# Rows turned back by transposes, probabilities scaled ahead of their transposes, a new order, and two adjacency blocks from ScalarE's queue

**Profiler page.** The page is one execution under the profiler, slowest core; times in us unless marked ns, Lnnn a source line. Parts: engine busy times, 40 slices in busy tenths (PEclk is TensorE's granted clock), DMA queues, the critical chain, the costliest instruction groups (busy, mean ns, idle before and its releaser), DMA issues.

```text
span 109.5 us, 1894 instructions; the slowest of 8 cores (109.1 to 109.5 us)
## 1 busy us (share of the span) xinstructions
PE 98.4 (90%) x639; PEld 69.4 (63%) x639; DVE 70.0 (64%) x244; ACT 52.8 (48%) x115; POOL 49.6 (45%) x73
## 2 busy tenths in 40 slices
PE   4999999999989799999999999999994999993760
PEld 1356667576744539869769899997652796652420
DVE  0677865231871886889199993723999877937611
ACT  4021636210022589996999996338684624110010
POOL 4025899899940392706689400001956006421300
PEclk9999999999999999999999999999999999999588
DMA  3999920000000000000000000000000000000001
GB/s 80 199 239 333 316 92 6 3 0 0 0 6 0 0 0 0 3 0 3 0 6 0 0 0 0 0 9 0 0 0 0 0 0 6 0 0 0 24 24 48
DMA packets 2457, 3.82 MB, mean 35 GB/s; under 512 B 272, under 2 KB 1296, under 8 KB 2448
## 3 DMA queue, kind: packets, MB, share of 16 engines
q1 hardware_dynamic: 2016, 3.45, 11.3%
q10 hardware_dynamic: 432, 0.26, 0.8%
HBM read 3.44 MB, written 0.26 MB: 34 GB/s over the span
## 4 chain that ended last, share of the span: by engine, by line
PE 68%; DVE 14%; DMA 7%; issue 3%; SPq 3%; POOL 1%; ACT 1%; DVEq 0%
PE banks_g L844 15%; PE banks_g L973 11%; DMA a_nat_g<-adj 7%; PE banks_g L959 6%; PE banks_g L936 4%; PE banks_g L876 3%; PE banks_g L912 3%; PE banks_g L920 3%; PE banks_g L816 3%; PE banks_g L905 2%; DVE stats_g L607 2%; SPq L355 2%; PE banks_g L792 2%; PE banks_g L829 2%; DVE probs_g L703 2%
## 5 line engine op out<-in xcount | busy, mean ns | idle before, releaser
L381 POOL TENSOR_TENSOR rstd_g<-vareps_g,nhalf 128x2 f32<-128x2 f32 x16 | 11.2, 703 | 26.3 <-DVE vareps_g L623 26.3
L692 DVE TENSOR_TENSOR banks_g<-banks_g,a_nat_g 128x512 f32<-128x512 f32 x16 | 11.1, 693 | 3.2 <-PE banks_g L942 3.1
L546 ACT ACTIVATE probs_g<-probs_g,negmax_g 128x512 f32<-128x512 f32 x16 | 11.6, 728 | 2.8 <-DVE negmax_g L703 2.8
L442 POOL TENSOR_TENSOR k_lo_g<-k_t_g,k_hi_g 128x512 fp32r<-128x512 f32 x4 | 5.1, 1277 | 16.3 <-ACT k_hi_g L525 16.2
L711 DVE TENSOR_TENSOR pt_lo_g<-banks_g,pt_hi_g 128x512 fp32r<-128x512 f32 x16 | 10.7, 680 | 1.8 <-ACT pt_hi_g L553 1.7
L844 PE MATMUL banks_g<-at_g,u_g 128*64 128x256 f32 x96 | 11.6, 384 | 0.0
L703 DVE CUSTOM_DVE_ANT_0 probs_g<-banks_g,gate_g 128x512 f32<-128x512 f32 x16 | 10.9, 684 | 0.3
L553 ACT ACTIVATE pt_hi_g<-banks_g 128x512 fp32r<-128x512 f32 x16 | 9.5, 605 | 1.7 <-PE banks_g L959 1.6
L778 PE MATMUL banks_g<-ones_row,ones_bf 128*128 128x512 bf16 x27 | 8.5, 481 | 1.4 <-POOL ones_row L369 1.4
L973 PE MATMUL banks_g<-pt_hi_g,v_hi_g 128*128 128x256 f32 x32 | 9.7, 303 | 0.0
L959 PE MATMUL banks_g<-ident,probs_g 128*128 128x128 f32 x64 | 9.4, 274 | 0.3 <-DVE pt_lo_g L711 0.2
(11 more groups left out here) (106 smaller groups left out, 222.1 us busy)
## 6 DMA issues: line engine op xcount, KB each, us to landing
a_nat_g<-adj SPq DMA_DIRECT2D x8, 256.0 KB, 6.8
square<-w_square SPq DMA_DIRECT2D x1, 800.0 KB, 9.3
x_in_g<-x SPq DMA_DIRECT2D x2, 128.0 KB, 4.8
tall<-w_tall SPq DMA_DIRECT2D x1, 131.5 KB, 8.0
orders<-w_cheb ACTq DMA_DIRECT2D x1, 128.0 KB, 3.1
out<-x_out_g SPq DMA_DIRECT2D x2, 64.0 KB, 1.7
out<-x_out_g ACTq DMA_DIRECT2D x2, 64.0 KB, 1.7
```

The source lines that it names most:

```text
L381: gp.tensor_tensor(g.rstd[:, r], g.vareps[:, r], nhalf[:, 0:ROWS], ALU.pow).then_inc(g.rstd_done, 1)
L546: sc.activation(g.probs[:, i, :], g.probs[:, i, :], ACT.Exp, bias=g.negmax[:, i:i + 1], scale=-1.0, accum_out=g.total[:, i:i + 1]).then_in ...
L692: ve.tensor_tensor(score_bank(g, i), score_bank(g, i), g.a_nat[:, i, :], ALU.mult)\
```

**Timings so far.**

| what | before |
|---|---|
| time, median of 3 runs (lowest to highest) | 112.19 us (112.04 to 112.49) |
| the profiled execution's own time | 111.32 us |
| its span on the slowest core | 109.5 us (8 cores: 109.1 to 109.5) |
| TensorE (PE) matmul busy | 98.4 us, 90% |
| VectorE (DVE) busy | 70.0 us, 64% |
| ScalarE (ACT) busy | 52.8 us, 48% |
| GpSimd (POOL) busy | 49.6 us, 45% |
| chain that ended last, by engine | PE 68%, DVE 14%, DMA 7%, issue 3%, SPq 3% |
| TensorE's granted clock | 9 tenths or more, but in the last three of 40 slices 5, 8, 8 |

**Reference program.**

```python
h = jnp.maximum(_layernorm(x, axis=-1), 0.0)
x = x + _L0_gnn_ref(h, adj, ...)      # Chebyshev, K = 4, rows scaled by d = rowsum ** -0.5 on both sides
h = jnp.maximum(_layernorm(x, axis=-1), 0.0)
x = x + _L1_gnn_ref(h, adj, ...)      # encoder, two masked attention layers (width 128), MLP
h = jnp.maximum(_layernorm(x, axis=-1), 0.0)
x = x + _L2_gnn_ref(h, adj, ...)      # relu(D (adj + I) D (h @ kernel))
h = jnp.maximum(_layernorm(x, axis=-1), 0.0)
x = x + _L3_gnn_ref(h, adj)           # t = adj @ h; where(t > 0.5, 1, 0)

# one attention layer of _L1_gnn_ref
scores = jnp.einsum('bnd,bmd->bnm', q, k)
att = jax.nn.softmax(scores * mask - NEG * (1.0 - mask), axis=2)
return jnp.einsum('bnm,bmd->bnd', att, v)
```

**Patch.**

- `spread_roots` lays out only the roots of the third layer (four matmuls per graph, eight before) and stands after the Chebyshev layer.
- In the Chebyshev layer ScalarE copies each product (`copy_y`), TensorE turns it back by plain transposes (`turn_back`) into another bank, and VectorE makes the next operand from it with per-row scalars, the squared inverse roots (`square_roots`, GpSimd) and terms that were copied out of PSUM and scaled earlier (`lay_terms`, `lay_x`, `next_term`).
- In attention VectorE inverts each block's total and scales its probabilities (`invert`, `scale_probs`) before they are transposed. `spread_inv`, `copy_inv` and `normalise` are gone; ScalarE copies the product of attention (`take`).
- `busy` has three steps of 3 matmuls for two of 8 and 5.
- ScalarE's queue issues blocks 1 and 3 of g0's adjacency ahead of the Chebyshev weights; SyncE's queue issues the others.
- The order of all four engines is new. At the end, TensorE's order before was `mlp3_1-1 prop4_first-0 prop4-0 prop3_first-1 prop3-1 ... prop4_first-1 prop4-1`; now both graphs' MLPs come first, then both third layers, then both last ones.

The diff, with TensorE's order whole and those of the other engines, the buffers and the registration of steps left out:

```diff
--- before.py
+++ after.py
@@ -29,77 +29,80 @@
 TILES = 2
 EXACT = 2
 WARM_UP = 14
-BUSY = (8, 5)
+BUSY = (3, 3, 3)
...
     "tensor": """
-        turn_a0-0 busy0-0 busy1-0 turn_a1-0 turn_a2-0 ht_cheb_0-0 turn_a0-1 ht_cheb_1-0 turn_a1-1 turn_a3-0
-        cheb_weights-0 spread_roots-0 prop0_first-0 prop0-0 turn_a2-1 ht_cheb_0-1 fold0_0-0 turn_a3-1 fold0_1-0
-        ht_cheb_1-1 prop1_first-0 prop1-0 cheb_weights-1 fold1_0-0 fold1_1-0 spread_roots-1 prop0_first-1
-        prop2_first-0 prop0-1 prop2-0 fold0_0-1 fold0_1-1 fold2_0-0 fold2_1-0 prop1_first-1 prop1-1 fold1_0-1
-        ht_enc_0-0 fold1_1-1 ht_enc_1-0 prop2_first-1 encode-0 prop2-1 keys_0.1-0 fold2_0-1 fold2_1-1
-        keys_1.1-0 queries_0.1-0 queries_1.1-0 scores0.1-0 ht_enc_0-1 ht_enc_1-1 scores1.1-0 encode-1
-        values.1-0 scores2.1-0 turn0.1-0 keys_0.1-1 scores3.1-0 queries_0.1-1 queries_1.1-1 keys_1.1-1
-        turn1.1-0 turn2.1-0 scores0.1-1 scores1.1-1 turn3.1-0 attend_0.1-0 spread_inv.1-0 attend_1.1-0
-        queries_0.2-0 keys_0.2-0 queries_1.2-0 keys_1.2-0 scores2.1-1 turn0.1-1 scores0.2-0 scores1.2-0
-        values.1-1 scores2.2-0 values.2-0 turn1.1-1 scores3.2-0 turn0.2-0 scores3.1-1 turn2.1-1 turn1.2-0
-        attend_0.1-1 turn2.2-0 turn3.2-0 attend_0.2-0 turn3.1-1 spread_inv.2-0 attend_1.2-0 mlp1_first_0-0
-        mlp1_0-0 spread_inv.1-1 attend_1.1-1 keys_0.2-1 mlp1_first_1-0 keys_1.2-1 mlp1_1-0 mlp2_0-0
-        queries_0.2-1 queries_1.2-1 mlp2_1-0 mlp3_0-0 scores0.2-1 mlp3_1-0 scores1.2-1 values.2-1 scores2.2-1
-        turn0.2-1 scores3.2-1 prop3_first-0 turn1.2-1 prop3-0 turn2.2-1 turn3.2-1 fold3_0-0 fold3_1-0
-        attend_0.2-1 spread_inv.2-1 attend_1.2-1 mlp1_first_0-1 mlp1_0-1 mlp1_first_1-1 mlp1_1-1 mlp2_0-1
-        mlp2_1-1 mlp3_0-1 mlp3_1-1 prop4_first-0 prop4-0 prop3_first-1 prop3-1 fold4_0-0 fold4_1-0 fold3_0-1
-        fold3_1-1 prop4_first-1 prop4-1 fold4_0-1 fold4_1-1""".split(),
+        turn_a0-0 busy0-0 turn_a1-0 ht_cheb_0-0 ht_cheb_1-0 busy1-0 turn_a2-0 turn_a3-0 cheb_weights-0
+        turn_a0-1 prop0_first-0 prop0-0 turn_a1-1 ht_cheb_0-1 turn_back0-0 turn_a2-1 prop1_first-0 prop1-0
+        busy2-0 turn_back1-0 ht_cheb_1-1 turn_a3-1 prop2_first-0 prop2-0 cheb_weights-1 turn_back2-0
+        prop0_first-1 prop0-1 turn_back0-1 spread_roots-0 prop1_first-1 prop1-1 ht_enc_0-0 ht_enc_1-0
+        turn_back1-1 encode-0 prop2_first-1 prop2-1 keys_0.1-0 keys_1.1-0 turn_back2-1 queries_0.1-0
+        queries_1.1-0 spread_roots-1 scores0.1-0 scores1.1-0 ht_enc_0-1 ht_enc_1-1 values.1-0 encode-1
+        scores2.1-0 scores3.1-0 keys_0.1-1 queries_0.1-1 queries_1.1-1 keys_1.1-1 turn0.1-0 turn1.1-0
+        scores0.1-1 scores1.1-1 turn2.1-0 attend_0.1-0 turn3.1-0 values.1-1 scores2.1-1 scores3.1-1
+        attend_1.1-0 keys_0.2-0 queries_0.2-0 queries_1.2-0 keys_1.2-0 turn0.1-1 turn1.1-1 scores0.2-0
+        scores1.2-0 values.2-0 scores2.2-0 turn2.1-1 turn3.1-1 attend_0.1-1 scores3.2-0 attend_1.1-1
+        queries_0.2-1 keys_0.2-1 keys_1.2-1 queries_1.2-1 turn0.2-0 turn1.2-0 scores0.2-1 scores1.2-1 turn2.2-0
+        turn3.2-0 attend_0.2-0 scores2.2-1 values.2-1 turn0.2-1 scores3.2-1 mlp1_first_0-0 mlp1_0-0
+        attend_1.2-0 turn1.2-1 mlp1_first_1-0 mlp1_1-0 mlp2_0-0 turn2.2-1 turn3.2-1 attend_0.2-1 mlp2_1-0
+        mlp3_0-0 attend_1.2-1 mlp1_first_0-1 mlp1_0-1 mlp1_first_1-1 mlp1_1-1 mlp2_0-1 mlp3_1-0 mlp2_1-1
+        mlp3_0-1 prop3_first-0 mlp3_1-1 prop3-0 fold3_0-0 fold3_1-0 prop3_first-1 prop3-1 fold3_0-1 fold3_1-1
+        prop4_first-0 prop4-0 prop4_first-1 fold4_0-0 prop4-1 fold4_1-0 fold4_0-1 fold4_1-1""".split(),
...
@@ -352,7 +362,8 @@
             for g in graphs:
                 sp.dma_start(g.x_in[:], x[g.n]).then_inc(g.x_loaded, 16)
                 for i in range(RB):
-                    sp.dma_start(g.a_nat[:, i, :], adj_d[g.n][:, i, :]).then_inc(g.a_loaded[i], 16)
+                    if g.n or i % 2 == 0:
+                        sp.dma_start(g.a_nat[:, i, :], adj_d[g.n][:, i, :]).then_inc(g.a_loaded[i], 16)
             sp.dma_start(tall[:], w_tall).then_inc(tall_in, 16)
             sp.dma_start(square[:], w_square).then_inc(square_in, 16)
             for g in graphs:
...
@@ -392,6 +403,11 @@
                 r = part(h)
                 gp.tensor_tensor(g.dinv[:, r], g.rs[:, r], nhalf[:, 0:ROWS], ALU.pow).then_inc(g.root_done, 1)

+            def square_roots(g):
+
+                pool.wait_ge(g.root_done, PARTS)
+                gp.tensor_tensor(g.d_square[:], g.dinv[:, 0:RB], g.dinv[:, 0:RB], ALU.mult).then_inc(g.squared, 1)
+
             def more_roots(g):

                 pool.wait_ge(g.rowsums, RB)
...
@@ -469,6 +485,8 @@
         @block.scalar
         def _(act):
             sc = nc.scalar
+            for i in range(1, RB, 2):
+                act.dma_start(graphs[0].a_nat[:, i, :], adj_d[0][:, i, :]).then_inc(graphs[0].a_loaded[i], 16)
             act.dma_start(orders[:], w_cheb).then_inc(cheb_in, 16)

             def copy_a(i):
@@ -482,20 +500,18 @@
             def copy_ht(l):
                 def f(g, h):
                     act.wait_ge(g.ht_ready, nth(l, h))
-                    if l:
-
-                        act.wait_ge(g.cheb_ready, 2 * TILES)
                     sc.activation(g.h_t[:, h, :], ht_bank(g, h), ACT.Copy).then_inc(g.ht_copied, 1)
                 return f

             def copy_rows(g):
                 act.wait_ge(g.rows_ready, 1)
-                sc.activation(g.d_rows[:].rearrange("p d n -> p (d n)"), rows_bank(g), ACT.Copy).then_inc(g.rows_copied, 1)
-
-            def copy_y(g):
-
-                act.wait_ge(g.y_ready, PROP_LAST + 1)
-                sc.activation(g.y_t[:].rearrange("p b n -> p (b n)"), y_bank(g), ACT.Copy).then_inc(g.y_copied, 1)
+                sc.activation(g.d_rows[:], rows_bank(g), ACT.Copy).then_inc(g.rows_copied, 1)
+
+            def copy_y(p):
+                def f(g):
+                    act.wait_ge(g.y_ready, p + 1)
+                    sc.activation(g.y_t[:].rearrange("p b n -> p (b n)"), y_bank(g), ACT.Copy).then_inc(g.y_copied, 1)
+                return f

             def encode(g):
                 act.wait_ge(tall_in, 16)
@@ -555,9 +571,11 @@
                         .then_inc(g.pt_high, 1)
                 return f

-            def copy_inv(g, a):
-                act.wait_ge(g.inv_ready, a + 1)
-                sc.activation(g.inv_row[:], inv_bank(g), ACT.Copy).then_inc(g.inv_copied, 1)
+            def take(h):
+                def f(g, a):
...
@@ -658,32 +676,57 @@
                 ve.tensor_scalar(c[2], c[2], 2.0, None, ALU.mult).then_inc(orders_done, 1)
                 ve.tensor_scalar(c[3], c[3], -4.0, None, ALU.mult).then_inc(orders_done, 1)

-            def scale_y(p):
-                def f(g):
-                    dve.wait_ge(g.y_ready, p + 1)
-                    dve.wait_ge(g.rows_copied, 1)
-                    ve.tensor_tensor(g.y_t[:].rearrange("p b n -> p (b n)"), y_bank(g),
-                                     g.d_rows[:, 1 if p == PROP_GCN else 0, :], ALU.mult).then_inc(g.y_copied, 1)
-                return f
-
-            def cheb_term(p):
+            def scale_y(g):
+
+                dve.wait_ge(g.y_ready, PROP_GCN + 1)
+                dve.wait_ge(g.rows_copied, 1)
+                ve.tensor_tensor(g.y_t[:].rearrange("p b n -> p (b n)"), y_bank(g), g.d_rows[:], ALU.mult)\
+                    .then_inc(g.y_copied, 1)
+
+            def first_term(g, h):
+                r = part(h)
+                dve.wait_ge(g.cheb_ready, 2 * TILES)
+                dve.wait_ge(g.root_done, h + 1)
+                ve.tensor_tensor(g.u[:, r, :], term_bank(g, h, K - 1), over_channels(g.dinv[:, r]), ALU.mult)\
+                    .then_inc(g.u_ready, 1)
+
+            def lay_terms(g, h):
+
+                r = part(h)
+                dve.wait_ge(g.cheb_ready, 2 * TILES)
+                dve.wait_ge(g.root_done, h + 1)
+                ve.tensor_tensor(g.low_terms[:, r, :, :].rearrange("p i k c -> p i (k c)"),
+                                 terms(g, h)[:, :, C:3 * C],
+                                 g.dinv[:, r].unsqueeze(2).to_broadcast([P, ROWS, 2 * C]), ALU.mult)\
+                    .then_inc(g.terms_laid, 1)
+
+            def lay_x(g, h):
+                r = part(h)
+                dve.wait_ge(g.cheb_ready, 2 * TILES)
+                dve.wait_ge(g.xb_done, 1)
+                ve.tensor_tensor(g.x_first[:, r, :], term_bank(g, h, 0), g.x_b[:, r, :], ALU.add).then_inc(g.x_laid, 1)
+
+            def turned(g, i):
+                return turned_bank(g)[:, i * C:(i + 1) * C]
+
+            def next_term(p):
                 def f(g, h):

-                    r = part(h)
-                    if p:
-                        dve.wait_ge(g.fold_ready, nth(p - 1, h))
-                    else:
-                        dve.wait_ge(g.cheb_ready, 2 * TILES)
-                        dve.wait_ge(g.root_done, h + 1)
```

(165 more changed lines are left out.)

88 lines of the change are left out of this document (36 added, 52 removed).

**Effect.** Faster: a run takes 5.1% less time than it did.

The changed kernel took 106.4 us (median of 4 runs, 106.24 to 106.80), the kernel before 112.34 us in the same comparison (112.04 to 112.74). The ratio is 0.9485 with a 95% interval of 0.9444 to 0.9525: 5% faster, by 5.9 us. The profiled execution took 106.42 us at a span of 104.6 us on its slowest core; before these were 111.32 and 109.5 us. In some executions of any of these kernels a whole die runs at a lower clock; the ratios and the averages over cores leave these out.

A forecast was written before the change was run, and what follows sets the result against it. The prediction took TensorE's own work in the long middle part to bound the kernel. Its terms, 1.8 + 1.4 - 1.0 + 1.0 + 0.5 = 3.7 us gained, gave about 108.5 us, range 105.6 to 111.6.

The forecast's parts named there:

- TensorE's work falls by 4.7 us, in attention nearly one for one: TensorE: spreadings and identity matmuls taken out, 4.7 us together; in attention this should shorten the time nearly one for one.
- Half of the Chebyshev saving passes, 1.4 us: Chebyshev part: three engines alternate short steps, so only half of TensorE's 2.9 us saving was let through, 1.4 us.
- the earlier blocks bring 0.5 us: Start of the kernel: issuing graph 0's blocks earlier was to gain 0.5 us.
- VectorE's extra work is charged at 1 us: Attention: 16 scalings and 16 reciprocals added on VectorE make each transpose wait for a longer chain, charged 1 us.
- the bound of 0.68: VectorE: a 128x512 pass took 0.68 us, taken as upper bound for a scaling that reads no PSUM.
- The rival of the forecast: Attention and tail: VectorE sets the pace, two chains exposed at lowered clock, near 114.5 us; slower by over 0.5%: 0.11.
- The hole from 80 to 90 us gives back 1 us: Graph 1's second attention, nearly alone: TensorE idled 1.8 us; closer graphs should give back about 1 us.
- I expect no gain there: End: both third layers, then both last ones, expose a normalisation chain again; no gain expected, though the last product took 3.5 us.

**Why the prediction was right, and what it had wrong.**

The forecast was 108.5 us in a range of 105.6 to 111.6, faster with a chance of 0.84; measured were 106.4 us. The direction and the range held; it put the gain at 3.7 us where 5.9 us came. Its sum had no term for TensorE's clock, and that is what is missing: 2.1 us. What came off at full clock was about 3.9 us, close to the 3.7 of the sum, but that closeness is in part luck, as the single terms did not all hold.

**The main cause, outright.** Two things add up. (1) About 2.1 us were TensorE's clock. In the profiled execution of the kernel before, every core lost it after one of two long waits (1.6 and 2.2 us). With matmuls of ones put into those two waits and nothing else changed, the kernel before took 110.4 us instead of 112.5. The changed kernel has no wait of that length after its warm-up; the longest is 1.0 us on the slowest core and 1.2 us on any. (2) About 3.9 us came off at full clock: cores of the kernel before with a granted clock of 0.994 or more had a mean span of 108.0 us (47 core spans in 19 executions), those of the changed kernel 104.15 us (25 in 4). About 1.8 us of this lie ahead of the first attention score, which began at 36.1 us instead of 37.9, and they stay when the scaling is taken out (36.3 us). The rest, behind that score, came only with the scaled probabilities and the new order together, in the placements that were run. With the scaling taken out of the changed kernel it took 111.25 us; with the scaling alone put into the kernel before it took 126.75 us; with the new end of the order alone 113.5 us. No run gives that rest to one of the two.

**TensorE's work falls by 4.7 us, in attention nearly one for one.** Its busy time did fall by 4.5 us, from 98.4 to 93.9, but part of that was not in the sum. The matmuls of ones were busy for 1.0 us less (8.5 to 7.5 us), and the products of the last layer for 1.3 us less (5.4 to 4.1 us), since the last one no longer ran at half clock. With the 4.7 us removed that would be 7.0, so some 2.5 us of busy time came back in other steps, and no run says in which. One for one in attention is not shown either. The attention stretch became 3.2 us shorter, but besides 1.8 us of transposes it lost 24 records of other work to the end, about 3 us (an estimate from their rows in the changed kernel: 1.0, 1.1, 0.5 and 0.6 us). Attention and end together became 3.1 us shorter, of which about 1.2 us are the last product at full clock (in the kernel before it took 3.50 us on the slowest core and 2.27 us on the one core that had full clock there). The transposes of the inverse totals were also more than work: taking the scaling out of the changed kernel cost 4.8 us, because the product of attention then waits for three engines in a row, and 4.0 us of TensorE's waits were for it.

**Half of the Chebyshev saving passes, 1.4 us, and the earlier blocks bring 0.5 us.** The stretch up to the first score became 1.8 us shorter, so the size of the sum of the two is right. The second term does not show: with all blocks from one queue the changed kernel took 106.0 us. The first has another place than the forecast gave it. The first Chebyshev product began at 13.05 us instead of 15.40, with the 1.0 us of root spreading gone from the way to it; from there to the first score the changed kernel took 23.1 us against 22.5, with about 1 us of other work moved in (one adjacency block's transposes, 3 matmuls of ones). So little of the cheaper turning back shows. The Chebyshev part alone was not run on the kernel before, so this is argued from the stretches.

**VectorE's extra work is charged at 1 us.** Nothing near 1 us shows in the changed kernel. A scaling took 0.49 us (median; 0.61 us mean, since two were held up), under the bound of 0.68, and TensorE's idle time in attention rose only from 1.9 to 2.25 us. But this holds only in the new order. The rival of the forecast was that VectorE sets the pace, the clock drops and some 6 us come back. With the scaling put into the old order it came to that and more: 14 us lost, with TensorE waiting 10.1 us for scaled probabilities and a mean clock of 0.94 to 0.96 on the cores of the profiled execution.

**The hole from 80 to 90 us gives back 1 us.** TensorE's busy time in that window went from 8.16 to 9.96 us, but the window holds other steps now. Over the whole attention stretch TensorE's idle time did not fall (1.9 us before, 2.25 us after), so the 1 us is not shown as a gain of its own. The waits of the end did shrink: there the idle time went from 6.3 to 4.6 us.

**"I expect no gain there", of the end.** This step failed. The forecast had read that the last product was slow (3.5 us where 1.8 was normal), but left its price out of the sum; with the clock kept up through both waits, the kernel before is 2.1 us faster. From 102 to 104 us the granted clock was 0.50, after TensorE had been busy for 0.07 of 2 us (core 7, 100 to 102 us). The new order fills the end with both graphs' layers in turn; the longest waits behind the last product with the values are near 0.5 us, and on the slowest core the clock stays at 1.00. The windows at the bottom of a fall show 0.50 and those outside one 1.00; values between are means over a window with both. The Trainium skill (TensorE: Matmul & The Clock Gate, "What's actually happening") also knows only full and half for this gate; the trace agrees.

**The metric.** The slowest of eight cores sets the time. The profiled execution before hid this, since all its cores were at 0.975 to 0.984. Over 19 executions of the kernel before the slowest core averaged 110.4 us where cores at full clock had 108.0. A wait that costs a core its clock only sometimes costs the program nearly always.

**What to carry to other kernels.**

Where a row near the end takes twice its usual time, look at the granted clock of that stretch on every core and price it in: a change that fills the wait gets it back, and a few matmuls of ones in the wait show how much that is. A gain from moving work to another engine isn't a sum of busy times. The same scaling made a difference of 4.8 us in the order made for it, when it was taken out, and cost 14 us in the order of before; in both runs the other steps were placed in one way by hand. When a diff brings new operations and a new order, treat them as one change, and don't expect its pieces to add up. A window of fixed times before and after a reordering may hold different steps; compare stretches between the same two steps, and count what moved across the cut.

**What the hardware showed beyond that.**

The scalings took 0.49 us, but two of the sixteen took 1.41 and 1.55 us. From the timeline of the changed kernel, VectorE:

```profile
43.91 1.41 DVE L768 TENSOR_SCALAR probs_g<-probs_g,inv_total_g 128x512 f32<-128x512 f32 x1
...
48.55 1.55 DVE L768 TENSOR_SCALAR probs_g<-probs_g,inv_total_g 128x512 f32<-128x512 f32 x1
```

and GpSimd:

```profile
43.75 1.28 POOL L468 TENSOR_TENSOR v_lo_g<-v_n_g,v_hi_g 128x512 fp32r<-128x512 f32 x1 [4.00 <-ACT v_hi_g L556]
...
48.53 1.29 POOL L458 TENSOR_TENSOR k_lo_g<-k_t_g,k_hi_g 128x512 fp32r<-128x512 f32 x1 [1.95 <-ACT k_hi_g L541]
```

Both started just after a GpSimd operation of 1.3 us and ended 0.3 us behind it. The first of the two long waits of the kernel before has the same shape: VectorE's last step of graph 0's third normalisation took 1.35 us instead of 0.29 (core 0) while GpSimd subtracted `v_lo` for 1.26 us from 82.69 us on, and TensorE waited for it. The Trainium skill has a rule for it (SBUF — State Buffer, "SBUF: two separate sides"): the pair of ports that VectorE and GpSimd share is locked for a whole instruction, and the other engine blocks, if VectorE's instruction runs in a mode that uses both its ports or has two inputs in SBUF. The trace agrees in these three places; no run here took the GpSimd operation away, so the cause is argued.
